# Per-row softmax weights kept as 128x512 and turned by VectorE, in a layer of two mixtures of experts around an attention

## What was changed

In the scores pass VectorE multiplies the scores by a mask of ones and zeros and sums over the 8 rows, which leaves a row's own 16 columns per head as 128x16x16. One softmax runs over them. The weights are then spread to 32 columns (a row's own half of each pair of rows) and turned by VectorE's transpose, which turns 32x32 blocks; 128x512 is stored, by SyncE. TensorE's four items that turned the weights and ScalarE's four copies are gone. In the values pass VectorE spreads the loaded 128x512 to 128x2048, in two operations with a mask, at the head of its tile, before the normalisation; SyncE loads the next weights once that is done.

```diff
-            self.attn = dram("attention_weights", (NT, P, HEADS * P))
+            self.attn = dram("attention_weights", (NT, P, HEADS * Q))
...
-            prob_bufs = [sb(f"prob{b}", [P, 4, P]) for b in range(3)]
-            prob = [prob_bufs[g % 3] for g in range(4)]
-            prob_t = [sb(f"prob_t{b}", [P, BANK]) for b in range(2)]
-            shift = sb("shift", [P, HEADS])
+            own = sb("own", [P, BANK])
+            two = sb("two", [P, 2, HEADS])
+            compact = sb("compact", [P, HEADS, HEADS])
+            peak = sb("peak", [P, HEADS])
             total = sb("total", [P, HEADS])
+            spread = sb("spread", [P, HEADS, 2, HEADS])
+            prob_t = sb("prob_t", [P, HEADS * Q])
...
+                def store(n):
+                    sp.wait_ge(prob_done, n + 1)
+                    sp.dma_start(row(self.attn, n), prob_t[:]).then_inc(pt_stored, 16)
...
-                    elif s < TB + 4:
+                    else:
                         g0 = (s - TB) * 4
...
-                    else:
-                        g = s - TB - 4
-                        pe.wait_ge(prob_done, n * 4 + (g + 1))
-                        if g < 2:
-                            pe.wait_ge(masked, n * 4 + (g + 3))
-                        else:
-                            pe.wait_ge(pt_copied, n * 4 + (g - 1))
-                        for q in range(4):
-                            mm = nc.tensor.transpose(ps_b[s % 2][:, q * P:(q + 1) * P], prob[g][:, q, :], self.ident[:])
-                        mm.then_inc(pt_done, 1)
...
-                def exp(n, g):
-                    act.wait_ge(shifted, n * 4 + (g + 1))
-                    for q in range(4):
-                        c = g * 4 + q
-                        last = nc.scalar.activation(prob[g][:, q, :], prob[g][:, q, :], ACT.Exp,
-                                                    bias=shift[:, c:c + 1], scale=HD ** -0.5,
-                                                    accum_out=total[:, c:c + 1])
-                    last.then_inc(exp_done, 1)
-
-                def copy_prob(n, g, first=False):
-                    act.wait_ge(pt_done, n * 4 + (g + 1))
-                    b = g % 2
-                    if not (first and g < 2):
-                        act.wait_ge(pt_stored[b], n * 32 + 16 * (g // 2))
-                    nc.scalar.copy(prob_t[b][:], ps_b[b][:]).then_inc(pt_copied, 1)
-                    act.wait_ge(pt_copied, n * 4 + (g + 1))
-                    act.dma_start(row(self.attn, n)[:, g * BANK:(g + 1) * BANK], prob_t[b][:]).then_inc(pt_stored[b], 16)
+                def exp(n):
+                    act.wait_ge(shifted, n + 1)
+                    nc.scalar.activation(compact[:], compact[:], ACT.Exp, scale=HD ** -0.5).then_inc(exp_done, 1)
 
                 def back(n, x_next):
-                    first = isinstance(n, int) and n == 0
                     copy_t(n)
                     x_next()
-                    exp(n, 0)
-                    exp(n, 1)
-                    exp(n, 2)
-                    copy_prob(n, 0, first)
-                    exp(n, 3)
-                    for g in range(1, 4):
-                        copy_prob(n, g, first)
+                    exp(n)
...
-                def shift_scores(n, g):
-
-                    c = slice(g * 4, g * 4 + 4)
+                def take(n, g):
+
                     dve.wait_ge(sc_done, n * 4 + (g + 1))
-                    if g == 3:
-                        dve.wait_ge(pt_done, n * 4 + 1)
-                    nc.vector.tensor_tensor(prob[g][:], ps_b[g % 2][:].rearrange("p (q c) -> p q c", q=4),
-                                            mask[:].unsqueeze(1).to_broadcast([P, 4, P]), ALU.add).then_inc(masked, 1)
+                    if not (isinstance(n, int) and n == 0 and g == 0):
+                        dve.wait_ge(reduced, n * 4 + g)
+                    nc.vector.tensor_tensor(own[:].rearrange("p (q c) -> p q c", q=4),
+                                            ps_b[g % 2][:].rearrange("p (q c) -> p q c", q=4),
+                                            mask[:].unsqueeze(1).to_broadcast([P, 4, P]), ALU.mult).then_inc(masked, 1)
                     dve.wait_ge(masked, n * 4 + (g + 1))
-                    nc.vector.tensor_reduce(shift[:, c], prob[g][:], AX.X, ALU.max).then_inc(peaked, 1)
-                    dve.wait_ge(peaked, n * 4 + (g + 1))
-                    nc.vector.tensor_scalar(shift[:, c], shift[:, c], -HD ** -0.5, None, ALU.mult).then_inc(shifted, 1)
-
-                def divide(n, g):
-                    c = slice(g * 4, g * 4 + 4)
-                    dve.wait_ge(exp_done, n * 4 + (g + 1))
-                    nc.vector.reciprocal(total[:, c], total[:, c]).then_inc(inv_done, 1)
-                    dve.wait_ge(inv_done, n * 4 + (g + 1))
-                    nc.vector.tensor_tensor(prob[g][:], prob[g][:],
-                                            total[:, c].unsqueeze(2).to_broadcast([P, 4, P]), ALU.mult).then_inc(prob_done, 1)
+                    if g == 0 and not (isinstance(n, int) and n == 0):
+                        dve.wait_ge(soft, n * 5)
+                    nc.vector.tensor_reduce(compact[:, g * 4:g * 4 + 4, :],
+                                            own[:].rearrange("p (q t h) -> p q h t", q=4, h=HEADS), AX.X,
+                                            ALU.add).then_inc(reduced, 1)
+
+                def to_peak(n):
+                    dve.wait_ge(reduced, n * 4 + 4)
+                    nc.vector.tensor_reduce(peak[:], compact[:], AX.X, ALU.max).then_inc(soft, 1)
+                    dve.wait_ge(soft, n * 5 + 1)
+                    nc.vector.tensor_tensor(compact[:], compact[:], peak[:].unsqueeze(2).to_broadcast([P, HEADS, HEADS]),
+                                            ALU.subtract).then_inc(shifted, 1)
+
+                def weights(n):
+                    dve.wait_ge(exp_done, n + 1)
+                    nc.vector.tensor_reduce(total[:], compact[:], AX.X, ALU.add).then_inc(soft, 1)
+                    dve.wait_ge(soft, n * 5 + 2)
+                    nc.vector.reciprocal(total[:], total[:]).then_inc(soft, 1)
+                    dve.wait_ge(soft, n * 5 + 3)
+                    nc.vector.tensor_tensor(compact[:], compact[:], total[:].unsqueeze(2).to_broadcast([P, HEADS, HEADS]),
+                                            ALU.mult).then_inc(soft, 1)
+                    dve.wait_ge(soft, n * 5 + 4)
+                    if not (isinstance(n, int) and n == 0):
+                        dve.wait_ge(prob_done, n)
+                    nc.vector.tensor_tensor(spread[:], compact[:].unsqueeze(2).to_broadcast([P, HEADS, 2, HEADS]),
+                                            two[:].unsqueeze(1).to_broadcast([P, HEADS, 2, HEADS]), ALU.mult
+                                            ).then_inc(soft, 1)
+                    dve.wait_ge(soft, n * 5 + 5)
+                    if not (isinstance(n, int) and n == 0):
+                        dve.wait_ge(pt_stored, n * 16)
+                    nc.vector.transpose(prob_t[:], spread[:].rearrange("p g t h -> p (g t h)")).then_inc(prob_done, 1)
 
                 def back(n, x_next):
-                    shift_scores(n, 0)
-                    shift_scores(n, 1)
                     x_next()
-                    divide(n, 0)
-                    shift_scores(n, 2)
-                    divide(n, 1)
-                    shift_scores(n, 3)
-                    divide(n, 2)
-                    divide(n, 3)
+                    for g in range(4):
+                        take(n, g)
+                    to_peak(n)
+                    weights(n)
...
+                nc.vector.tensor_reduce(two[:], mask[:].rearrange("p (a t h) -> p t h a", a=4, t=2), AX.X,
+                                        ALU.max).then_inc(two_done, 1)
+                dve.wait_ge(two_done, 1)
...
-                nc.gpsimd.memset(mask[:], 0.0).then_inc(mask_step, 1)
+                nc.gpsimd.memset(mask[:], 1.0).then_inc(mask_step, 1)
                 pool.wait_ge(mask_step, 1)
-                nc.gpsimd.affine_select(out=blocks, in_=blocks, compare_op=ALU.is_ge, fill=NEVER, base=0,
+                nc.gpsimd.affine_select(out=blocks, in_=blocks, compare_op=ALU.is_ge, fill=0.0, base=0,
...
+            blocks = sb("blocks", [P, HEADS, Q])
+            quad = sb("quad", [P, 4, Q])
...
-                        self.hold(sp, a_done, n * 2)
+                        self.hold(sp, p_done, n * 2)
                         sp.wait_ge(x2_stored, n * 16)
-                    sp.dma_start(prob_t[:].rearrange("p g t h -> p (g t h)"), row(self.attn, n)).then_inc(p_in, 16)
+                    sp.dma_start(blocks[:].rearrange("p g c -> p (g c)"), row(self.attn, n)).then_inc(p_in, 16)
...
-                            pe.wait_ge(p_in, n * 16 + 16)
+                            pe.wait_ge(p_done, n * 2 + 1)
+                        if s == 7:
+                            pe.wait_ge(p_done, n * 2 + 2)
...
```

(69 more changed lines are left out.)

## The computation

```python
q = (x @ wq.T).reshape(b, s, H, HD)          # H = 16 heads of HD = 64
k = (x @ wk.T).reshape(b, s, H, HD)
v = (x @ wv.T).reshape(b, s, H, HD)
q = apply_rope(q, inv_freq)
k = apply_rope(k, inv_freq)
scores = jnp.einsum('bshd,bstd->bsht', q, k) / jnp.sqrt(jnp.float32(HD))
weights = jax.nn.softmax(scores, axis=-1)
attn = jnp.einsum('bsht,bstd->bshd', weights, v)
return attn.reshape(b, s, HIDDEN) @ wo.T
```

## Where the time went without the edit

| | |
|---|---|
| Time, median of 3 runs | 7098.22 us (7097.46 to 7100.58) |
| The profiled execution | 7095.32 us, span 7093.6 us |
| TensorE / VectorE / ScalarE busy, whole span | 95% / 60% / 33% |
| The same in 2900 to 3000 us (scores pass) | 100% / 67% / 53%, granted clock 1.00 |
| The same in 4100 to 4200 us (values pass) | 97% / 44% / 30%, granted clock 1.00 |
| VectorE operation on 128x512 / 128x1024 | 0.69 us / 1.22 us |
| Normalisation of an x tile on VectorE, values pass | 4.65 us (4106.52 to 4111.17) |
| Store of weights, 256 KB, x128 | 2.1 us to landing (median) |
| Load of weights, 1024 KB, x32 | 5.7 us to landing (median) |

### Profiler output for the unedited kernel

One profiled execution on the slowest core, in us unless ns is written; L12 is line 12 of the kernel. 1 busy time (PEld: TensorE's weight loads), 2 busy tenths in 40 slices (PEclk: granted clock), 3 DMA queues, 4 the chain that ended last, 5 costly groups with the idle time before them and its releaser, 6 DMA issues. The chain is left out here.

```text
span 7093.6 us, 118134 instructions
## 1 busy us (share of the span) xinstructions
PE 6740.7 (95%) x32880; PEld 5395.7 (76%) x32881; DVE 4252.1 (60%) x5790; ACT 2327.4 (33%) x3591; POOL 1733.7 (24%) x2033
## 2 busy tenths in 40 slices
PE   5799999999999969999988999979999999999998
PEld 2578888878888858887876777757888888888886
DVE  8676666666676746666654433435655655665654
ACT  5232323222232225555552222222322222232322
POOL 0333333333333300000000000003434333343343
PEclk9899999999999979999999999989999999999999
DMA  8888897888988821111112222256666666667664
GB/s 288 191 176 174 168 193 156 179 173 169 193 176 184 177 80 46 49 47 44 50 64 98 106 103 106 106 136 177 178 172 181 168 173 171 176 176 182 179 179 127
DMA packets 589817, 1041.86 MB, mean 147 GB/s; under 512 B 42161, under 2 KB 444081, under 8 KB 577200
## 3 DMA queue, kind: packets, MB, share of 16 engines
q1 hardware_dynamic: 462464, 663.56, 38.2%
q0 software_dynamic: 108864, 344.03, 18.7%
q10 hardware_dynamic: 18432, 33.56, 1.3%
HBM read 756.83 MB, written 306.71 MB: 150 GB/s over the span
## 5 line engine op out<-in xcount | busy, mean ns | idle before, releaser
L744 POOL DMA_INDIRECT m_xg<-normalized_rows,m_x_at x1080 | 1107.2, 1025 | 474.5 <-issue 227.8
L76 PE MATMUL m_ps_g<-m_w_hi,m_x_hi 128*128 128x512 f32 x2112 | 861.3, 408 | 84.8 <-DVE m_x_lo L981 80.4
L76 PE MATMUL m_ps_o<-m_w_hi,m_m_hi 128*128 128x512 f32 x2112 | 841.9, 399 | 16.9 <-DVE m_m_lo L1018 11.5
L78 PE MATMUL m_ps_o<-m_w_hi,m_m_lo 128*128 128x512 f32 x2112 | 841.2, 398 | 0.0
L77 PE MATMUL m_ps_o<-m_w_lo,m_m_hi 128*128 128x512 f32 x2112 | 840.4, 398 | 0.0
L77 PE MATMUL m_ps_g<-m_w_lo,m_x_hi 128*128 128x512 f32 x2112 | 839.6, 398 | 0.0
L78 PE MATMUL m_ps_g<-m_w_hi,m_x_lo 128*128 128x512 f32 x2112 | 838.7, 397 | 0.0
L78 PE MATMUL m_ps_u<-m_w_hi,m_x_lo 128*128 128x512 f32 x2112 | 837.8, 397 | 0.0
L76 PE MATMUL m_ps_u<-m_w_hi,m_x_hi 128*128 128x512 f32 x2112 | 837.5, 397 | 0.0
L77 PE MATMUL m_ps_u<-m_w_lo,m_x_hi 128*128 128x512 f32 x2112 | 837.0, 396 | 0.0
L887 ACT CAST m_w_hi<-m_turned_gate_down 128x1024 fp32r<-128x1024 f32 x512 | 500.0, 1047 | 810.6 <-PE m_ps_o L78 702.8
(11 more groups left out here) (267 smaller groups left out, 12259.3 us busy)
## 6 DMA issues: line engine op xcount, KB each, us to landing
m_nat_gate_down<-n_L_ffn_gate_weight_dram SPq DMA_DIRECT2D x264, 512.0 KB
m_nat_up<-in_L_ffn_up_weight_dram SPq DMA_DIRECT2D x264, 512.0 KB, 13.7
m_nat_gate_down<-n_L_ffn_down_weight_dram SPq DMA_DIRECT2D x128, 512.0 KB, 15.2
turned_down_weights<-m_turned_gate_down SPq DMA_DIRECT2D x32, 2048.0 KB, 17.4
m_turned_gate_down<-turned_down_weights SPq DMA_DIRECT2D x32, 2048.0 KB, 8.7
attention_weights<-s_prob_t ACTq DMA_DIRECT2D x128, 256.0 KB, 2.1
v_prob_t<-attention_weights SPq DMA_DIRECT2D x32, 1024.0 KB, 5.7
m_xg<-normalized_rows,m_x_at POOLq DMA_INDIRECT x1080
```

What stands on the lines that cost most here:

```text
L76: nc.tensor.matmul(out, x_hi, w_hi, start=start, stop=False)
L78: return nc.tensor.matmul(out, x_lo, w_hi, start=False, stop=stop)
L744: nc.gpsimd.indirect_dma_start(xg[:, t.par, b * 256:(b + 1) * 256], None, self.xn.rearrange("n (a h) -> (n a) h", a=4), bass.IndirectOffse ...
```

## Timing with the edit

New time over old: 0.9904, so faster.

The changed kernel takes 7028.96 us (median of 4 runs, 7023.33 to 7035.14) against 7097.84 us before (4 runs, 7097.28 to 7100.58): a ratio of 0.9904, 95% interval 0.9891 to 0.9918. That is 69 us faster, where 55 had been forecast.

The account below looks back on a forecast made before the run. The prediction took TensorE, busy 100% of the scores pass, as the bound. From 7098 us it took 58 for the turns and 4 for the tail, added 4 for the values pass and 3 for the mask: 7043 us, range 7016 to 7068.

Parts of the forecast that it names:

- A group of turns costs 0.45 us, 58 us in all.: Scores pass, TensorE: four groups of four weight transposes per tile go, 0.45 us each; over 32 tiles 58 us saved.
- VectorE's work stays about the same and does not reach TensorE.: Scores pass, per tile: VectorE loses some 9.7 us, gains about 9; k's rotation under 1 us late, some 5 us slack.
- The shorter tail of the last tile and the wait for a new mask, -4 and +3 us.: Scores pass's last tile: tail about 4 us shorter; the start waits about 3 us for a new mask.
- The values pass gives back 4 us.: Values pass: weight load of 2.1 to 3.4 us, then VectorE's chain before the output projection; -21 to +16 us, likeliest +4.
- The strongest way to the other side, a small load that takes as long as the large one,: Values pass: load still takes 5.7 us, period grows 2.8 us in 31 tiles, 87 us; kernel about 7126 us; slower: 0.03.

## Review

### Why the prediction held, and which of its terms were off

The main cause stands as forecast. **The kernel is faster because TensorE, which fills the scores pass, no longer turns the weights.** Of the 69 us, 52.2 are the scores pass (1049.9 to 997.7 us). With four groups of transposes put back on TensorE at the same places, of a constant table and read by nobody, the pass took 1049.8 us again, while VectorE, ScalarE and the DMA queues did the changed kernel's work. With one transpose in place of four in the kernel before, and all else kept, the pass fell by 26.5 us. So it is TensorE's own time, and not waits, copies or DMA traffic. Part of the forecast's closeness is luck: of its 55 us, 58 were for the turns, which gave 52, and 7 were taken off for a longer values pass and a wait, where the pass gave 9 to 12 and the wait didn't come.

- *A group of turns costs 0.45 us, 58 us in all.* Right in kind, somewhat too large. The pass lost 52.2 us in 31 tiles, 1.68 us a tile, 0.42 us a group. The 0.45 came from one group and a neighbouring stretch of three matmuls that took 0.69 us. Where the turns are gone, three matmuls take 0.70 us in a long row. The four groups of the 32nd tile lie behind the pass.
- *VectorE's work stays about the same and does not reach TensorE.* The second half held: TensorE is at 100% before and after. The first half missed: VectorE's work on a tile's weights rose from 9.6 to 10.2 us, where a fall from 9.7 to about 9 was forecast, because the sum over the 8 rows took 1.03 us where 0.69 was assumed. Its busy share went from 67% to 74%, in a tile 1.7 us shorter. The chain still ends as the k projection ends: k's rotation waits for the projection only once in 32 tiles, as the next fence shows, so it starts as soon as VectorE is free (2929.74 in one tile), and TensorE turns the first of k's rows some 8 us after that.

In the groups by line of the kernel after (busy us, mean ns, then the idle time before and its releaser):

```profile
L1337 DVE TENSOR_REDUCE s_compact<-s_own 128x64 f32<-128x512 f32 x128 | 131.5, 1028 | 7.0
...
L1317 DVE TENSOR_TENSOR s_k_rows<-s_ps_k,s_cos 128x512 f32<-128x512 f32 x32 | 22.1, 691 | 7.0 <-PE s_ps_k L77 6.9
```

- *The shorter tail of the last tile and the wait for a new mask, -4 and +3 us.* Together the way from the last k matmul to the first residual got 2.8 us shorter. The tail gave that: SyncE issues the load of the next pass's first projection weights 28.5 us after the last k matmul before (3705.22) and 25.4 us after it now (3655.00), 3.1 us less. TensorE's own tail got shorter by more, but the last tile's scores then still pass through VectorE's softmax, its transpose and the store, so TensorE's wait for the projection weights grew from 12.3 to 17.4 us. The mask cost nothing that the trace shows: GpSimd had it by 3691.8 us, and VectorE waited for the first x tile until 3694.28.

The timeline before (one line) and after (two):

```profile
3705.22 0.94 SPq L1061 DMA_DIRECT2D vw_nat<-in_L_attn_wv_dram  x2
```
```profile
3655.00 0.95 SPq L1060 DMA_DIRECT2D vw_nat<-in_L_attn_wv_dram  x2
...
3694.28 1.29 DVE L104 BATCH_NORM_STATS2 v_norm_stats<-v_xt 128x6 f32<-128x512 f32 x2 [4.14 <-DMA v_xt<-after_first_moe]
```

- *The values pass gives back 4 us.* This step failed: the pass got 12.2 us shorter, 9.4 of it without the one slow tile of before. The load was sized well (3.1 us in the median, against 2.1 to 3.4 forecast, and 5.7 for the 1 MB). What was too long is VectorE's chain behind it: 8.5 us of summed durations and 0.4 us for waits. From the weights' landing to the end of the second split the chain of one tile took 8.1 us (4113.88 to 4121.98), as an operation that needs nothing from the one ahead starts some 0.1 us before that one's recorded end: from the first spread to the normalisation it is 2.28 us, not 2.44, and from there to the first split 4.54, not 4.65. The projection then begins 11.23 us after the load's issue, not 11.83 as before. With the values pass of before behind the new scores pass, that pass took 920.9 us, and TensorE waited 27.6 us for the 1 MB load. The change takes these waits away; what VectorE's chain puts in their place is 18.1 us, by the run of the next point, so 9 us are won.
- *The strongest way to the other side, a small load that takes as long as the large one,* did not come: 3.1 us. But the mechanism that it stood on is there. VectorE's chain now holds TensorE up in the values pass: VectorE waits 127 us in all for the small load, and with the load issued ahead of the stores, and nothing else changed, the wait went, the pass fell from 911.5 to 893.4 us and the kernel to 7011.7 us.

TensorE's busy share could not have shown the main gain: it is 100% in the scores pass of both kernels. The Trainium skill, "Perfetto Trace Analysis", section "Identifying the Most-Contended Engine", says that matmul busy time is a poor measure of how close TensorE is to its limit, because matmuls are pipelined. This trace agrees: the share reads the same in a pass that does the same projections in 52 us less.

### What to carry to other kernels

Where TensorE had no idle time, moving its small side work (here turns by a matmul with the identity) to an engine with a third of its time free paid the whole distance that the work took in the matmul stream, since the other engine's chain still ended in time; read that distance from the starts of the matmuls around it, and not from the durations of its records. If the work goes with smaller intermediate data, look at the stage that reads it: a load that gets shorter can move the bound to the engine that unpacks it, and then the time at which the load is issued counts. A chain on one engine is better taken from the starts of its operations in the trace than from a sum of their durations.

### What was not expected of the hardware

- A transpose recorded with 273 ns costs 0.07 to 0.08 us in a row of four between projections, as the kernel before showed with one transpose in place of four; a group of one then costs some 0.2 us, half as much as a group of four (0.42 us).
- VectorE's sum of 512 floats over a stride of 16 elements to 64 results took 1028 ns, the maximum of 512 contiguous floats to 4 results 687 ns before. The addition is not what costs: over 256 contiguous floats to 16 results a sum took 420 ns and a maximum 421. The Trainium skill, "SBUF — State Buffer", section "Door 1: The DMA port swizzle (why `[64,N]` ≈ `[32,N]`)", says that SBUF is read in lines of 16 bytes and that each step into a new line pays a penalty. The longer time here fits that, but no run here changed the stride alone.
